# A vision tower's patch embedding: image strips over 112 partitions, token rows without the class row

**Trace summary.** One profiled execution on the slowest core, in us unless ns is written; L12 is line 12 of the kernel. 1 busy time (PEld: TensorE's weight loads), 2 busy tenths in 40 slices (PEclk: granted clock), 3 DMA queues, 4 the chain that ended last, 5 costly groups with the idle time before them and its releaser, 6 DMA issues. The chain is left out here.

```text
span 3592.5 us, 72918 instructions
## 1 busy us (share of the span) xinstructions
PE 3238.9 (90%) x23896; PEld 2974.8 (83%) x23896; DVE 2186.3 (61%) x4797; ACT 1519.6 (42%) x2779; POOL 1554.7 (43%) x2555
## 2 busy tenths in 40 slices
PE   0888979999999999999998699999999999999993
PEld 0888968888888888888887598889999898898993
DVE  0443457777777777777776355555555555555551
ACT  0222245555555555555554334444434344444431
POOL 0122213444444444444444455555555555555551
PEclk9998989999999999999999799999999999999997
DMA  8888511111111111111110334444444344444445
GB/s 107 126 143 144 114 41 39 37 33 37 37 37 37 32 37 37 37 35 35 37 37 29 84 89 92 92 95 90 86 85 88 82 92 93 92 92 85 84 82 156
DMA packets 230933, 261.07 MB, mean 73 GB/s; under 512 B 84060, under 2 KB 210156, under 8 KB 226920
## 3 DMA queue, kind: packets, MB, share of 16 engines
q1 hardware_dynamic: 123144, 190.43, 21.9%
q0 software_dynamic: 106496, 64.25, 11.2%
q10 hardware_dynamic: 1232, 5.60, 1.2%
HBM read 185.54 MB, written 87.38 MB: 76 GB/s over the span
## 5 line engine op out<-in xcount | busy, mean ns | idle before, releaser
L1257 POOL DMA_INDIRECT sum_rows<-y_sb,target x256 | 481.4, 1880 | 475.3 <-ACT y_sb L1357 342.2
L116 PE MATMUL y_ps<-w_hi,he_hi 128*119 128x256 f32 x2048 | 586.6, 286 | 0.0
L117 PE MATMUL y_ps<-w_lo,he_hi 128*119 128x256 f32 x2048 | 581.8, 284 | 0.0
L118 PE MATMUL y_ps<-w_hi,he_lo 128*119 128x256 f32 x2048 | 579.7, 283 | 0.0
L1248 POOL DMA_INDIRECT xe<-x_rows,source x256 | 340.1, 1329 | 254.4 <-issue 223.0
L1349 ACT ACTIVATE act_out<-u_ps,b_col 128x476 f32<-128x476 f32 x512 | 336.2, 657 | 263.9 <-DVE he_lo L1424 158.5
L116 PE MATMUL u_ps<-xe_hi,w_hi 128*128 128x476 f32 x1024 | 387.2, 378 | 0.0
L118 PE MATMUL u_ps<-xe_hi,w_lo 128*128 128x476 f32 x1024 | 387.0, 378 | 0.0
L117 PE MATMUL u_ps<-xe_lo,w_hi 128*128 128x476 f32 x1024 | 385.7, 377 | 0.0
L116 PEld LDWEIGHTS y_ps<-w_hi,he_hi 128*119 128x119 f32 x2048 | 377.7, 184 | 0.9
L117 PEld LDWEIGHTS y_ps<-w_lo,he_hi 128*119 128x119 f32 x2048 | 377.3, 184 | 1.0
(11 more groups left out here) (192 smaller groups left out, 7715.4 us busy)
## 6 DMA issues: line engine op xcount, KB each, us to landing
w_raw<-in_L_ffn_w_dram SPq DMA_DIRECT2D x64, 1024.0 KB, 7.5
raw<-in_x_dram SPq DMA_DIRECT2D x56, 588.0 KB
h_in<-h_rows SPq DMA_DIRECT2D x64, 198.0 KB
res<-h_rows SPq DMA_DIRECT2D x64, 198.0 KB
out_dram<-sum_rows SPq DMA_DIRECT2D x4, 3152.0 KB, 26.4
h_rows<-h_out SPq DMA_DIRECT2D x64, 196.0 KB
sum_rows<-res SPq DMA_DIRECT2D x64, 99.0 KB
x_rows<-x SPq DMA_DIRECT2D x64, 99.0 KB
```

Of the source, the lines that this page charges most:

```text
L116: pe.matmul(out, w_hi, x_hi, start=start, stop=False)
L117: pe.matmul(out, w_hi, x_lo, start=False, stop=False)
L118: return pe.matmul(out, w_lo, x_hi, start=False, stop=stop)
L1257: pool.indirect_dma_start(sum_rows, bass.IndirectOffsetOnAxis(target[p][:, j:j + 1], 0), y_sb[:, j, :], None, compute_op=ALU.add).then_inc ...
```

**Timings so far.**

| what | value |
|---|---|
| median of 3 runs (lowest to highest) | 3588.94 us (3572.73 to 3590.66) |
| the profiled execution's span | 3592.5 us |
| busy over the span | PE 90%, PEld 83%, DVE 61%, POOL 43%, ACT 42% |
| first load of a later group issued | 73.87 us |
| DMA share in the 40 slices of 0 to 440 us | 8 or 9 tenths in most up to slice 37, then 7, 2, 0 |
| TensorE busy from 440 to 460 us, the end of the embedding | 15.90 us |
| TensorE busy from 700 to 1600 us (attention) | 871.72 of 900 us |

**Task.**

```python
patches = raw_pixels.reshape(B, C, NP_SIDE, PATCH, NP_SIDE, PATCH)
patches = patches.transpose(0, 2, 4, 1, 3, 5).reshape(B, NUM_PATCHES, PATCH_DIM)
x = jnp.einsum('bnd,de->bne', patches, W_embed) + b_embed
h = x + pos_embed
h = jnp.concatenate([jnp.broadcast_to(cls_tok, ...), h], axis=1)
h = h + attention(layernorm(h))
h = h + experts(layernorm(h))
```

**Patch.** A group's strips are now taken in their order in DRAM, (image, channel, patch row): three transfers load 112 strips each, one to a partition, so that a partition holds strips of different images and channels. The transposes leave the columns of `xt_ps` in that order, and the two evictions, now two instructions each, write them in the order (channel, image, patch row). `h_rows` holds patch rows only, so a group is stored with one transfer of 112 partitions; attention loads the class row and the patch rows with three transfers instead of one. The position rows are loaded with one transfer for each patch row instead of one for each image.

```diff
-    h_rows = nc.dram_tensor("h_rows", [(IMAGES + 1) * TOKENS, D], F32, kind="Internal").ap()
+    h_rows = nc.dram_tensor("h_rows", [IMAGES * PATCHES + 1, D], F32, kind="Internal").ap()
...
-def images_in(x, g, b):
-    n = g * GROUP + b
-    image = x[n:n + 1, :, :, :] if isinstance(n, int) else x[bass.ds(n, 1), :, :, :]
-    return image.rearrange("a c (ph py) w -> (a ph) c (py w)", py=PATCH)
+def strips_in(x, g, i):
+    strips = x.rearrange("n c (ph py) w -> (n c ph) (py w)", py=PATCH)
+    first = g * (CHANNELS * GP) + i * GP
+    return strips[first:first + GP, :] if isinstance(first, int) else strips[bass.ds(first, GP), :]
...
-            sp.dma_start(cls_sb[:, :], cls_tok[0, 0, :].partition_broadcast(IMAGES + 1)).then_inc(cls_loaded, 16)
+            sp.dma_start(cls_sb[:, :], cls_tok[0, 0, :].partition_broadcast(1)).then_inc(cls_loaded, 16)
...
-            sp.dma_start(h_rows.rearrange("(i n) d -> i n d", n=TOKENS)[:, 0, :], cls_sb[:, :]).then_inc(stored, 16)
+            sp.dma_start(h_rows[IMAGES * PATCHES:IMAGES * PATCHES + 1, :], cls_sb[:, :]).then_inc(stored, 16)
...
         def _(act):
-            for b in range(GROUP):
-                act.dma_start(early["raw0"][b * GRID:(b + 1) * GRID, :, :], images_in(x, 0, b)).then_inc(early["raw0_loaded"], 16)
+            for i in range(CHANNELS):
+                act.dma_start(early["raw0"][:, i, :], strips_in(x, 0, i)).then_inc(early["raw0_loaded"], 16)
...
-                                   raw[p][:, :, :].rearrange("p c (y x) -> p (c y) x", x=SIDE)[:, :, w * PATCH:(w + 1) * PATCH])
-        def xt3(t):
-            return t[:, :, :].rearrange("p (a b) t -> p a (b t)", a=2)
+                                   raw[p][:, :, :].rearrange("p i (y x) -> p (i y) x", x=SIDE)[:, :, w * PATCH:(w + 1) * PATCH])
+        def xt3(t, rows):
+            return t[:, :, :].rearrange("p (c rows) (b ph) -> p rows c b ph", rows=2, b=GROUP)[:, rows, :, :, :]
+        def strips_of(t, rows):
+            return t[:, rows, 0:CHANNELS * GP].rearrange("p (b c ph) -> p c b ph", b=GROUP, c=CHANNELS)
...
         def _(sp):
             def load(g, p):
-                for b in range(GROUP):
-                    sp.dma_start(raw[p][b * GRID:(b + 1) * GRID, :, :], images_in(x, g, b)).then_inc(raw_loaded[p], 16)
+                for i in range(CHANNELS):
+                    sp.dma_start(raw[p][:, i, :], strips_in(x, g, i)).then_inc(raw_loaded[p], 16)
...
-            for b in range(GROUP):
-                sp.dma_start(pos_b[b * GRID:(b + 1) * GRID, :, :],
-                             pos_embed[0].rearrange("(ph pw) e -> ph pw e", pw=GRID)).then_inc(pos_loaded, 16)
+            for ph in range(GRID):
+                sp.dma_start(pos_b[ph:GP:GRID, :, :],
+                             pos_embed[0, ph * GRID:(ph + 1) * GRID, :].partition_broadcast(GROUP)).then_inc(pos_loaded, 16)
...
-                for b in range(GROUP):
-                    row = (g * GROUP + b) * TOKENS + 1
-                    dst = h_rows[bass.ds(row, PATCHES), :] if not isinstance(row, int) else h_rows[row:row + PATCHES, :]
-                    sp.dma_start(dst.rearrange("(ph pw) e -> ph pw e", pw=GRID),
-                                 h_out[p][b * GRID:(b + 1) * GRID, :, :]).then_inc(h_stored[p], 16)
+                n = GROUP * PATCHES
+                dst = h_rows[g * n:g * n + n, :] if isinstance(g, int) else h_rows[bass.ds(g * n, n), :]
+                sp.dma_start(dst.rearrange("(r pw) e -> r pw e", pw=GRID), h_out[p][:, :, :]).then_inc(h_stored[p], 16)
...
                 for j in range(PCH):
-                    last = pe.transpose(xt_ps[w % 2][:, j // 3, j % 3 * GP:(j % 3 + 1) * GP],
+                    i, rows = j // 2, j % 2
+                    last = pe.transpose(xt_ps[w % 2][:, rows, i * GP:(i + 1) * GP],
                                         patch[w % 2][:, j * 128:(j + 1) * 128], ident[0:GP, 0:GP])
...
-                    act.activation(xt3(xt_hi[w % 2]), xt_ps[w % 2][:, :, 0:3 * GP], ACT.Copy).then_inc(hi_ready, 1)
+                    for rows in range(2):
+                        last = act.activation(xt3(xt_hi[w % 2], rows), strips_of(xt_ps[w % 2], rows), ACT.Copy)
+                    last.then_inc(hi_ready, 1)
...
             def low(n, w):
                 dve.wait_ge(hi_ready, n + 1)
-                dve.tensor_tensor(xt3(xt_lo[w % 2]), xt_ps[w % 2][:, :, 0:3 * GP], xt3(xt_hi[w % 2]).bitcast(F32),
-                                  ALU.subtract).then_inc(lo_ready, 1)
+                for rows in range(2):
+                    last = dve.tensor_tensor(xt3(xt_lo[w % 2], rows), strips_of(xt_ps[w % 2], rows),
+                                             xt3(xt_hi[w % 2], rows).bitcast(F32), ALU.subtract)
+                last.then_inc(lo_ready, 1)
...
                     if w == 1:
-                        wait(dve, h_stored[p], half * (16 * GROUP))
+                        wait(dve, h_stored[p], half * 16)
...
+            def load_tokens(at, into, loaded):
+                sp.dma_start(into[0:1, 0, :], cls_tok[0, :, :]).then_inc(loaded, 16)
+                sp.dma_start(into[1:TA, 0, :], patches(at, 0, TA - 1)).then_inc(loaded, 16)
+                sp.dma_start(into[:, 1, :], patches(at, TA - 1, TA)).then_inc(loaded, 16)
             def load_h(at):
                 wait(sp, xn_ready, upto(at, -2), waited)
-                sp.dma_start(h_in[at.par][:, :, :], rows(h_rows, at, 0, T2).rearrange("(t p) d -> p t d", t=2))\
-                    .then_inc(h_loaded[at.par], 16)
+                load_tokens(at, h_in[at.par], h_loaded[at.par])
             def load_res(at):
                 wait(sp, h1_stored[at.par], at.half * 32, waited)
                 wait(sp, x2_ready, upto(at, -2), waited)
-                sp.dma_start(res[at.par][:, :, :], rows(h_rows, at, 0, T2).rearrange("(t p) d -> p t d", t=2))\
-                    .then_inc(res_loaded[at.par], 16)
+                load_tokens(at, res[at.par], res_loaded[at.par])
...
-                wait(pool, res_loaded[at.par], at.half * 16 + 16, waited)
+                wait(pool, res_loaded[at.par], at.half * 48 + 48, waited)
```

More of the change, by code:

```diff
@@ L161, in tower_kernel @@
                 embed(nc, keep, early, x, b_embed, pos_embed, h_rows, slot_table, sum_rows)
-            attend(nc, keep, h_rows, sum_rows, x2_rows, slot_table)
+            attend(nc, keep, cls_tok, h_rows, sum_rows, x2_rows, slot_table)
         experts(nc, keep, w1, w2, b2, x2_rows, sum_rows, slot_table)
         finish(nc, sum_rows, out)
-def images_in(x, g, b):
-    n = g * GROUP + b
-    image = x[n:n + 1, :, :, :] if isinstance(n, int) else x[bass.ds(n, 1), :, :, :]
-    return image.rearrange("a c (ph py) w -> (a ph) c (py w)", py=PATCH)
+def strips_in(x, g, i):
+    strips = x.rearrange("n c (ph py) w -> (n c ph) (py w)", py=PATCH)
+    first = g * (CHANNELS * GP) + i * GP
+    return strips[first:first + GP, :] if isinstance(first, int) else strips[bass.ds(first, GP), :]
 def prepare(nc, keep, early, x, w_embed, w_qkv, b_qkv, w_proj, b_proj, proj_mat, gate_w, gate_b, b1,
@@ L189, in prepare @@
         b1_raw = sb("b1_raw", [EXPERTS, HIDDEN], F32)
-        cls_sb = sb("cls_sb", [IMAGES + 1, D], F32)
+        cls_sb = sb("cls_sb", [1, D], F32)
         empty_f = sb("empty_f", [128, ENTRY], F32)
@@ L390, in _ @@
             for p in range(2):
-                wait(sp, h_stored[p], 16 * GROUP * GROUPS // 2, waited)
+                wait(sp, h_stored[p], 16 * GROUPS // 2, waited)
             wait(sp, filled, 16 * (EMPTY_PARTS + TJ // 2))
@@ L396, in group @@
             def group(g, half, p):
-                wait(pool, raw_loaded[p], half * (16 * GROUP) + 16 * GROUP, waited)
+                wait(pool, raw_loaded[p], half * (16 * CHANNELS) + 16 * CHANNELS, waited)
                 for w in range(GRID):
@@ L464, in _ @@
             dve.tensor_tensor(we_lo[:, :, :], we_raw[:, :, :], we_hi[:, :, :].bitcast(F32), ALU.subtract).then_inc(w_ready, 1)
-            dve.wait_ge(pos_loaded, 16 * (1 + GROUP))
+            dve.wait_ge(pos_loaded, 16 * (1 + GRID))
             dve.tensor_tensor(pos_b[:, :, :], pos_b[:, :, :], be[:, :].unsqueeze(1).to_broadcast([GP, GRID, D]),
@@ L483, in group @@
                         if w + 1 == BY_DVE[0]:
-                            wait(dve, raw_loaded[p], half * (16 * GROUP) + 16 * GROUP)
+                            wait(dve, raw_loaded[p], half * (16 * CHANNELS) + 16 * CHANNELS)
                         wait(dve, turned, base + w)
@@ L498, in _, with attend @@
                     group(it * 2 + p, it, p)
-def attend(nc, keep, h_rows, sum_rows, x2_rows, slot_table):
+def attend(nc, keep, cls_tok, h_rows, sum_rows, x2_rows, slot_table):
     ident = keep["ident"]
@@ L604, in run, with patches @@
                 step(None, s)
+        def patches(at, first, count):
+            if at.known is None:
+                return h_rows[bass.ds(at.n * PATCHES + first, count), :]
```

(3 more changed lines are left out.)

**Effect.** Run time went down by 2.5%.

The changed kernel takes 3490.71 us (median; 3482.67 to 3494.75) against 3580.84 us before (3564.23 to 3590.66): a ratio of 0.975, 95% interval [0.9718, 0.9782], some 90 us. The profiled execution's span is 3480.9 us, before 3592.5 us.

A forecast was written before the change was run, and what follows sets the result against it. It took image loads at group boundaries to bound the embedding, then TensorE: products from 93 us plus 302 us end near 395 instead of about 456 us, some 60 us, taken as 55 in all: 3534 us, between 3505 and 3570 us.

The forecast's parts named there:

- Products begin at 93 us, as before: Start of the patch embedding: first product stays at 93 us, so products would end near 395 instead of about 456 us.
- Two of 16 DMA engines are left out, so the loads will take 14/16 of their time: Embedding's image loads: 0.89 busy read as 14.2 of 16 engines; using all cuts a group's loads from 45 to 39 us.
- a better spread over partitions may bring more: Embedding's image loads: spreading over more partitions might gain beyond the 14/16; no size given.
- The position load may delay the first product by up to 10 us: Embedding's start: position load, now 14 transfers of eight strips, delays up to 10 us; single class row gives some back.
- The stage becomes bound by TensorE: 112 units of 2.70 us, 302 us: Patch embedding: TensorE, no longer image loads, sets the pace; 112 units of 2.70 us make 302 us, gaining some 60 us.
- Evictions longer by 0.3 us fit into 0.8 us of slack: Embedding's evictions: a second instruction each adds an estimated 0.3 us, within 0.8 us of slack before the product.
- the case in which the change loses (3640 us): Embedding's evictions: runs of 14 elements double both to 3.2 us, units take about 3.7 us; slower by over 0.5% given 0.06.
- Three loads for one in attention lie off its path: Attention: it gets three loads instead of one, off its path; no time was charged for them.
- The prediction's 45 us a group: Embedding's image loads before the change: traffic from 74 to about 417 us, less other transfers, is 45 us per group.
- the 30 us for other transfers: Embedding's DMA traffic: an estimated 30 us of transfers other than image loads, subtracted before dividing by seven groups.

**Why the prediction was right or wrong.**

The prediction was 3534 us, from 3505 to 3570 us, 55 us faster than before; measured were 3490.71 us, some 90 us faster. The direction was right, the gain larger than the range allowed.

**The main cause** is the shape of the strips' loads in SBUF. Before, a transfer wrote 14 neighbouring partitions, three strips of 14,336 bytes to each, and moved 113 GB/s in a stretch of loads; after, a transfer writes one strip to each of 112 partitions and moves 256 GB/s in such a stretch. With these loads alone put back into the changed kernel it took 3561.66 us, 0.9965 of the kernel before [0.9941, 0.999], against 0.975 for the whole change: all but about 12 of the 90 us is the loads. They act in two places. The first product comes at 59.9 us instead of 93.0 us, and the embedding behind it takes 314.4 us instead of 363.3 us.

Two steps of that shape were measured apart. From three strips to one on each of the 14 neighbours (and so from eight transfers a group to 24) the kernel fell by 36 us, from 3561.66 to 3525.36 us; in the traces the embedding became 39 us shorter (360.9 to 321.8 us) and the first product came 7 us earlier. From there, with the same 14 strips written to partitions eight apart, it fell by 24 us to 3501.08 us; here the first product moved from 86.2 to 64.2 us, the embedding from 321.8 to 313.6 us, and the rate in a stretch of loads rose from 114 to 191 GB/s. In the loads of this second step only the destination's partitions differ: strips eight apart in DRAM, written to neighbouring partitions, moved at 111 GB/s and took 3525.05 us, in a single execution.

The Trainium skill, page "SBUF — State Buffer", section "Door 1: The DMA port swizzle (why [64,N] ≈ [32,N])", says that a transfer's rate follows from the number of SBUF's 16 ports that its partitions reach, and lists 104 GB/s for partitions 0 to 15, which reach four. By its table any 14 of the neighbours here reach four ports, for which it gives about 109 GB/s at best; the traces agree roughly, with 108 to 119 GB/s in stretches of loads, but 16 neighbours, which also reach four, moved 123 to 128 GB/s, more than the table's limit. Partitions eight apart reach eight ports by it, about 218 GB/s at best, and 191 to 196 GB/s were measured.

Point by point:

- *Products begin at 93 us, as before*: this is the step that failed and made the time miss; 33 of the 35 us by which the gain was forecast too small lie here. The prediction let the change act on the loads of later groups only, put its effect on the start at nothing, and even allowed up to 10 us for a slower position load. But the first group's strips share the DMA engines with the loads of the preparation, the last of which, the 2 KB of `bqk`, landed at 60.1 us before and at 29.7 us after; the first product moved from 93.0 to 59.9 us. In all eight traces it stands 29 to 34 us behind that landing. That the class row's one store instead of 65 rows did it is ruled out: with it kept and only the loads put back, `bqk` landed at 60.03 us again and the first product stood at 93.2 us.
- *Two of 16 DMA engines are left out, so the loads will take 14/16 of their time*: the mechanism failed too. The reading of the share was right (0.89 busy is 14.2 of 16 engines, and 16 neighbouring partitions gave 1.00), but as the cause it was worth 8% of rate: 123 GB/s against 114 GB/s. The busy share says that engines are occupied, not how fast they move data: at a share of 1.00 it was 123 GB/s with 16 neighbouring partitions and 256 GB/s with 112. The sign was there: a strip took 16 x 0.89 x 14,336 / 113 = 1807 ns, and 896 ns afterwards. That a better spread over partitions may bring more was said, and was put into no term of the sum.
- *The position load may delay the first product by up to 10 us*: it did not. From its first issue to the add that needs it passed 15.1 us (39.9 to 55.0) where it had been 17.8 us (70.4 to 88.2); with the strips' loads put back it took 18.2 us.
- *The stage becomes bound by TensorE: 112 units of 2.70 us, 302 us*: it did, off by 12 us, but not for the reason given. No wait for image data is left, a unit takes 2.70 us, and the stage took 314.4 us. No engine more was needed for most of it: with 14 neighbours in each transfer still, one strip to each, it took 321.8 us. So it was luck that the reading of the two engines led to the right bound. 9.4 us of the 12 us are seven waits of 1.3 us for `xt_lo` at the first product of a group, where the order of work across the loop's boundary has no product of the unit before to hide the evictions.
- *Evictions longer by 0.3 us fit into 0.8 us of slack*: right, and the estimate was high; two instructions of half the size took 0.06 us more than one, on either engine. Runs of 14 elements cost nothing that shows, so the case in which the change loses (3640 us) did not come.
- *Three loads for one in attention lie off its path*: right; attention took 1529.2 us against 1531.0 us.

Why one strip to a partition is faster than three is open. Single stretches of loads show little of it (108 GB/s with three strips, 114 to 119 GB/s with one), but from 120 to 360 us, stores included, the DMA engines moved 142 GB/s with three and 167 GB/s with one. That is enough to change what binds the embedding: the loads of successive groups were issued 46.3 us apart before and 45.2 us with three strips put back, but 38.4 us with one strip, against some 39 us that TensorE needs for a group, 14 units of 2.70 us and one wait of 1.3 us. (The prediction's 45 us a group was close to that, though no row shows the 30 us for other transfers in it.) Once TensorE binds, a faster load gains nothing more there: from 191 GB/s to 256 GB/s the embedding stayed at 313.6 and 314.4 us, and only the start still moved, by 4.3 us. The runs with three strips and with one also differ in the number of transfers, eight and 24 a group, and that was not taken apart; that an engine which is done goes on to partitions that others don't yet write is argued from the order of the transfers, not shown.

Of the remaining 0.35%, some 4 us can be seen in the traces: the single store of a group. From the last add of the embedding to attention's first feature product, where attention waits for the last store, it is 26.4 and 26.7 us in the two traces with eight transfers and 21.6 to 22.5 us in the six with one. In the whole time that does not stand out: with the store also put back in eight transfers the kernel took 3566.3 us, 0.999 of before [0.9955, 1.0024]. What the class row and the position load add stays open, and so do the 23 us by which the two profiled executions differ in the expert stage.

**What to carry to other kernels.**

Read a load's rate beside its busy share: share x 16 x bytes of a run / rate is the time of one run on one engine, and where that is long with nearly all engines busy, look at which partitions one transfer writes, before counting engines. Let one transfer span as many partitions as it can, one run to each, even if the rows then arrive in another order, when an engine that already touches each element (here the PSUM eviction) can put them right for almost nothing. And follow a faster transfer to everything else on the same engines: a third of this gain was a start that no longer waited for small loads behind large ones.

**What was not expected of the hardware.**

- With 16 neighbouring partitions in a transfer all 16 DMA engines were busy (share 1.00 to 1.03) at 123 to 128 GB/s; with 14 partitions spread eight apart, 14 engines (0.90 to 0.94) moved 191 to 196 GB/s. Fewer engines, half as much data again.
- Eight transfers with three strips to each of 14 neighbouring partitions were slower than 24 with one strip to each: 142 and 167 GB/s from 120 to 360 us, and 36 us of the kernel's time. Whether the strips in a row or the number of transfers does it is open.
- The last store of the embedding, alone on the DMA engines, reached 222 GB/s in eight transfers of 14 neighbouring partitions and 366 GB/s in one of 112. The eight are issued over some 4 us, so the partitions are not the only difference.
- An eviction of 128x672 from PSUM in two instructions with runs of 14 elements took 0.79 us on ScalarE and 0.92 us on VectorE, against 0.73 and 0.86 us in one instruction with runs of 336.
